# Attention and expert layer on one core: VectorE and ScalarE order of the attention step changed, inverse table summed in SBUF, initial loads recut by need

## The diff under test

The loads are recut: weights of the first product whole, the key weights as one tensor in two halves on two queues, the rows of tiles 0 and 1 apart from the others, the constants in two pieces, the router's weights moved to the other queue. Tiles 2 to 7 are normalised on GpSimd and transposed inside steps 0 and 1. In the attention step VectorE does the first normalization ahead of the router chain, ScalarE does both groups of exponentials ahead of the router's, and TensorE does the matmuls of the inverse table and of the ranks after the query products instead of ahead of the transposes. The inverse table is no longer accumulated in PSUM over all tiles but added to SBUF by VectorE once a tile; its one-hot rows are made by three wide instructions instead of eight.

```diff
                 h = slice(n * g, n * g + n)
                 return sp.dma_start(dst[:, h, :], src[:, h, :])
-            for g in range(2):
-                part(WQR, wqrp, g, 4).then_inc(ld[f"qr{g}"], 16)
-            for g in range(2):
-                part(KCA, kcqT_a, g, 8).then_inc(ld[f"kc{g}"], 16)
-                part(KCB, kcqp_b, g, 4).then_inc(ld[f"kc{g}"], 16)
+            sp.dma_start(WQR[:, :, :], wqrp).then_inc(ld["qr"], 16)
+            sp.dma_start(KC[:, 1, :, :], kc[:, 1, :, :]).then_inc(ld["kc1"], 16)
             for g in range(4):
                 part(WQ, wq, g, 4).then_inc(ld[f"wq{g}"], 16)
             sp.dma_start(KCKV[:, :, :], kckv).then_inc(ld["kckv"], 16)
             for g in range(2):
                 part(WO, woT, g, 8).then_inc(ld[f"wo{g}"], 16)
-            sp.dma_start(RW[:, :, :], rwT).then_inc(ld["router"], 16)
-            sp.dma_start(BI[:, :], bias).then_inc(ld["router"], 16)
             sp.dma_start(WGU[:, :, :, :], wgu).then_inc(ld["wgu"], 16)
             sp.wait_ge(m_done, 4)
...
-
-            gp.wait_ge(ld["kv"], 16)
-            gp.wait_ge(ld["const"], 16)
-            hd = DC // 2
-            for lo in (0, hd):
-                src = hd - lo
-                gp.tensor_tensor(KT1[:, :, lo:lo + hd], KVD[:, :, src:src + hd],
-                                 RS[:, lo:lo + hd].unsqueeze(1).to_broadcast([P, B, hd]), ALU.mult).then_inc(ropa, 1)
+                gp.tensor_tensor(RSTD[:, h], VE[:, h], MH[:, :].to_broadcast([P, h.stop - h.start]), ALU.pow).then_inc(ln_rstd, 1)
+
+            rstd(0, slice(0, FIRST))
+            rstd(1, slice(FIRST, T))
+            gp.wait_ge(ln_rstd, 2)
+            for t in range(FIRST, T):
+                gp.tensor_scalar(XN[:, t, :], X[:, t, :], MV[:, t, 0:1], RSTD[:, t:t + 1],
+                                 ALU.subtract, ALU.mult).then_inc(ln_late, 1)
             gp.wait_ge(ropc, 1)
...
-
-            for g in range(2):
-                part(WKR, wkrb, g, 4).then_inc(ld[f"qr{g}"], 16)
-            for g in range(2):
-                part(X, x, g, 4).then_inc(ld[f"x{g}"], 16)
-            act.dma_start(CN[:, :], const).then_inc(ld["const"], 16)
+            act.dma_start(WKR[:, :, :], wkrb).then_inc(ld["qr"], 16)
+            act.dma_start(KC[:, 0, :, :], kc[:, 0, :, :]).then_inc(ld["kc0"], 16)
+            act.dma_start(X[:, 0:FIRST, :], x[:, 0:FIRST, :]).then_inc(ld["x0"], 16)
+            act.dma_start(CN[:, 0:C_HALF], const[:, 0:C_HALF]).then_inc(ld["const0"], 16)
             act.dma_start(KVD[:, :, :], ctxd).then_inc(ld["kv"], 16)
+            act.dma_start(X[:, FIRST:T, :], x[:, FIRST:T, :]).then_inc(ld["x1"], 16)
+            act.dma_start(RW[:, :, :], rwT).then_inc(ld["router"], 16)
+            act.dma_start(BI[:, :], bias).then_inc(ld["router"], 16)
+            act.dma_start(CN[:, C_HALF:], const[:, C_HALF:]).then_inc(ld["const1"], 16)
             def rotated(g):
...
             for g in range(4):
                 rotated(g)
             for g in range(4):
                 compressed(g)
-            for g in range(4):
+            inputs(0)
+            for g in range(3):
                 absorbed(g)
-                inputs(g)
             act.wait_ge(setup, 2)
             def queries(t, g):
...
             def step(i):
                 xt2(i - 2)
                 exp(i, 0)
+                exp(i, 1)
                 top(i - 2)
-                exp(i, 1)
                 pt(i, 0)
                 queries(i + 1, 0)
                 pt(i, 1)
                 latent(i, 1)
             queries(0, 0)
+            absorbed(3)
             queries(0, 1)
             for i in range(T + 2):
                 step(i)
...
+                for t in some:
                     dve.wait_ge(ln_stats, t + 1)
                     dve.bn_aggr(MV[:, t, :], ST6[:, t, :]).then_inc(ln_aggr, 1)
-                dve.wait_ge(ln_aggr, T // 2 * (u + 1))
-                dve.tensor_scalar(VE[:, half.start:half.stop], MV[:, half.start:half.stop, 1], EPS, None,
+                dve.wait_ge(ln_aggr, some.stop)
+                dve.tensor_scalar(VE[:, some.start:some.stop], MV[:, some.start:some.stop, 1], EPS, None,
                                   ALU.add).then_inc(ln_eps, 1)
-            def normalize(u):
-                dve.wait_ge(ln_rstd, u + 1)
-                for t in range(T // 2 * u, T // 2 * (u + 1)):
-                    dve.tensor_scalar(XN[:, t, :], X[:, t, :], MV[:, t, 0:1], RSTD[:, t:t + 1],
-                                      ALU.subtract, ALU.mult).then_inc(ln_done, 1)
-
-            normalize(0)
+            def inputs(g):
+                dve.wait_ge(xt_done, g + 1)
+                dve.tensor_copy(XNT[:, :, 2 * g * P:(2 * g + 2) * P],
+                                bank[(6, 6, 7, 7)[g]][:, :].rearrange("p (c n) -> p c n", c=IC)).then_inc(xt_evac, 1)
+
+            statistics(0, range(0, FIRST))
+            dve.wait_ge(ln_rstd, 1)
+            for t in range(FIRST):
+                dve.tensor_scalar(XN[:, t, :], X[:, t, :], MV[:, t, 0:1], RSTD[:, t:t + 1],
+                                  ALU.subtract, ALU.mult).then_inc(ln_done, 1)
             dve.wait_ge(ld["kv"], 16)
-            dve.wait_ge(ld["const"], 16)
+            dve.wait_ge(ld["const0"], 16)
+            hd = DC // 2
+            for lo in (0, hd):
+                src = hd - lo
+                dve.tensor_tensor(KT1[:, :, lo:lo + hd], KVD[:, :, src:src + hd],
+                                  RS[:, lo:lo + hd].unsqueeze(1).to_broadcast([P, B, hd]), ALU.mult).then_inc(ropa, 1)
             dve.tensor_tensor(KR[:, :, :], KVD[:, :, :], RC[:, :].unsqueeze(1).to_broadcast([P, B, DC]),
                               ALU.mult).then_inc(ropa, 1)
             dve.wait_ge(ropa, 3)
             dve.tensor_tensor(KR[:, :, :], KR[:, :, :], KT1[:, :, :], ALU.add).then_inc(ropc, 1)
-            normalize(1)
             dve.wait_ge(kvt_done, 1)
             for v in range(2):
                 dve.tensor_copy(KVT[:, :, :].rearrange("p (c v) l -> p v c l", v=2)[:, v, :, :],
...
                     dve.wait_ge(rk, r)
                 dve.wait_ge(rk_done, t + 1)
-                dve.tensor_tensor(RK[:, :], bank[5][:, 0:E], RUN[:, :], ALU.add).then_inc(rk, 1)
+                dve.tensor_tensor(RK[:, :], bank[6][:, D + P:D + P + E], RUN[:, :], ALU.add).then_inc(rk, 1)
                 dve.wait_ge(rk, r + 1)
-                dve.tensor_tensor(RUN[:, :], bank[5][:, E:2 * E], RUN[:, :], ALU.add).then_inc(rk_read, 1)
+                dve.tensor_tensor(RUN[:, :], bank[6][:, D + P + E:D + P + 2 * E], RUN[:, :], ALU.add).then_inc(rk_read, 1)
             def rank_split(t):
...
                     dve.wait_ge(inv_done, t + 1)
+                    dve.tensor_tensor(OHS[:, :, :], IOTAH[:, :].unsqueeze(1).to_broadcast([P, TOPK, P]),
+                                      S4F[:, :].unsqueeze(2).to_broadcast([P, TOPK, P]), ALU.is_equal).then_inc(ohs_done, 1)
+                elif k == 1:
                     dve.wait_ge(ej_done, t + 1)
-                dve.tensor_scalar(OHS[:, k, :], IOTAH[:, :], S4F[:, k:k + 1], None, ALU.is_equal).then_inc(ohs_done, 1)
-                dve.tensor_scalar(VEJ[:, k, :], IOTAH[:, :], EJ4[:, k:k + 1], TOK[:, :],
-                                  ALU.is_equal, ALU.mult).then_inc(ohs_done, 1)
+                    dve.tensor_tensor(VEJ[:, :, :], IOTAH[:, :].unsqueeze(1).to_broadcast([P, TOPK, P]),
+                                      EJ4[:, :].unsqueeze(2).to_broadcast([P, TOPK, P]), ALU.is_equal).then_inc(ohs_done, 1)
+                else:
+                    dve.wait_ge(ohs_done, 3 * t + 2)
+                    dve.tensor_scalar(VEJ[:, :, :], VEJ[:, :, :], TOK[:, :], None, ALU.mult).then_inc(ohs_done, 1)
+
+            def inverse(t):
+                if no_tile(t):
...
+                dve.wait_ge(inv_done, t + 2)
+                dve.wait_ge(inv_read, t)
+                dve.tensor_tensor(INVT[:, :], bank[6][:, D:D + P], INVT[:, :], ALU.add).then_inc(inv_read, 1)
             def rank(t):
                 if no_tile(t):
                     return
                 rank_split(t)
-                for k in range(TOPK):
+                for k in range(3):
                     rank_rows(t, k)
-                dve.wait_ge(ohs_done, 8 * t + 8)
+                dve.wait_ge(ohs_done, 3 * t + 3)
...
                         output_weights(j)
+                norm(i, 0)
                 router(i - 2)
-                norm(i, 0)
                 residual(i - 1)
                 norm(i, 1)
+                if i == 0:
+                    inputs(1)
+                    inputs(2)
+                if i == 1:
+                    inputs(3)
                 norm2(i - 1)
                 weights(i - 2)
                 tally(i - 2)
+                inverse(i - 3)
...
-            dve.wait_ge(casts, 7)
-            dve.wait_ge(ld["router"], 32)
+            dve.wait_ge(casts, 8)
             dve.sem_inc(inv_done, 1)
             for i in range(T):
```

(129 more changed lines are left out.)

21 lines of the change are left out of this document (4 added, 17 removed).

## What the kernel has to compute

```python
# x: (16, 64, 256), ctx: (16, 64, 64), all float32
x = x + attention(layernorm(x), ctx)     # 16 heads, K = 128, D_C = 64, D_CQ = 192, R = 64
#   q_big = (x Wq^T) w_kc_q;  q_r = q_big W_qr;  k_r = rope(ctx) W_kr
#   attn = softmax(q_r k_r^T);  out = ((attn rope(ctx)) w_kc_kv) Wo^T
x = x + experts(layernorm(x))            # 16 experts, top 4, I = 224
#   logits = x router^T + bias; softmax, top 4, weights normalised
#   out_e = (silu(x gate_e) * (x up_e)) down_e, summed over the 4 with their weights
```

## Where the time went without the edit

| what | value |
|---|---|
| median of three runs | 305.25 us |
| the profiled execution: its own time, and its span | 305.76 us, 304.0 us |
| busy over the span: TensorE, VectorE, ScalarE | 247.0, 132.3, 126.7 us |
| DMA until 60 us: bytes, share of the 16 engines in most slices | 21.51 MB, over 90% |
| first query products of tile 0 start | 28.85 us |
| first transposes of tiles 0, 1, 2, 3, 4, 5, 6 start | 39.28, 50.18, 62.11, 73.89, 85.68, 97.47, 109.26 us |
| one step, 85.68 to 97.47: TensorE, VectorE, ScalarE busy | 11.41, 9.43, 8.77 of 11.79 us |
| granted TensorE clock until 120 us, 120 to 140, 140 to 150 | 1.00, 0.74, 0.51 |
| first expert matmul | 156.5 us |

### Profiler output for the unedited kernel

How to read it: one execution, slowest core, us unless ns; L and a number is a source line. 1 busy time by engine, 2 the same in 40 slices (tenths; PEclk the granted TensorE clock), 3 DMA queues, 4 the chain that set the end, 5 groups by cost and what they waited for, 6 DMA issues and landing times.

```text
span 304.0 us, 7421 instructions
## 1 busy us (share of the span) xinstructions
PE 247.0 (81%) x2051; PEld 175.3 (58%) x2052; DVE 132.3 (44%) x505; ACT 126.7 (42%) x513; POOL 116.1 (38%) x101
## 2 busy tenths in 40 slices
PE   8686989999999999672589799989899999998200
PEld 6575777878878887261346455555555555555100
DVE  0652425397787887748613233223223323323100
ACT  1543558768769668300034233233333333333000
POOL 1240000000000000000064687787777777887610
PEclk9999999999999999677589999999999999999855
DMA  7999999920010110100022533544443453455452
GB/s 270 384 415 451 455 347 248 300 69 19 19 39 2 39 36 3 36 7 29 2 75 46 97 64 60 90 79 65 73 78 63 77 89 63 72 92 71 63 91 60
DMA packets 15591, 35.23 MB, mean 116 GB/s; under 512 B 4256, under 2 KB 11424, under 8 KB 14944
## 3 DMA queue, kind: packets, MB, share of 16 engines
q0 software_dynamic: 7776, 11.10, 21.8%
q1 hardware_dynamic: 6928, 21.33, 19.6%
q10 hardware_dynamic: 864, 2.50, 2.2%
HBM read 27.51 MB, written 9.37 MB: 121 GB/s over the span
## 4 chain that ended last, share of the span: by engine, by line
PE 55%; DMA 21%; DVE 12%; issue 5%; ACT 1%; POOL 1%; SPq 1%; POOLq 0%; DVEq 0%
PE bank L1136 14%; DMA XN<-rows,IDX 13%; PE bank L957 9%; PE bank L1160 7%; PE bank L1014 5%; DMA STAGE<-wq 5%; PE bank L1002 3%; PE bank L1125 3%; PE bank L985 3%; PE bank L975 2%; DVE WORK L600 2%; PE bank L1149 2%; DVE WORK L839 1%; PE bank L901 1%; DMA out<-WORK,IDX 1%
## 5 line engine op out<-in xcount | busy, mean ns | idle before, releaser
L1136 PE MATMUL bank<-WGU,XN 128*128 x156 | 67.8, 557 | 0.0
L292 POOL TENSOR_TENSOR RSTD<-VE,MH 128x1 f32<-128x1 f32 x8 | 4.3, 542 | 112.8 <-DVE VE L619 112.8
L320 POOL DMA_INDIRECT XN<-rows,IDX x39 | 38.5, 988 | 13.5 <-issue 7.3
L1160 PE MATMUL bank<-STAGE,CA 112*128 x156 | 40.0, 379 | 0.0
L429 ACT ACTIVATE WORK<-bank,NM 128x64 f32<-128x64 f32 x128 | 38.0, 328 | 2.2 <-DVE NM L590 2.1
L1136 PEld LDWEIGHTS bank<-WGU,XN 128*128 128x128 f32 x156 | 26.4, 189 | 17.4 <-issue 14.6
L329 POOL DMA_INDIRECT out<-WORK,IDX x20 | 31.8, 1590 | 11.1 <-issue 5.3
L829 DVE TENSOR_TENSOR WORK<-WORK,bank 128x224 f32<-128x224 f32 x39 | 15.1, 387 | 45.6 <-ACT WORK L513 45.6
L1014 PE MATMUL bank<-N,WORK 128*128 128x256 f32 x128 | 33.7, 410 | 0.3 <-ACT WORK L365 0.3
L329 POOL DMA_INDIRECT odd<-WORK,IDX x19 | 30.1, 1586 | 8.5 <-issue 8.5
L957 PE MATMUL bank<-XNT,M 128*128 128x128 f32 x256 | 31.1, 275 | 2.6 <-issue 2.6
(11 more groups left out here) (134 smaller groups left out, 331.9 us busy)
## 6 DMA issues: line engine op xcount, KB each, us to landing
WGU<-wgu SPq DMA_DIRECT2D x1, 7168.0 KB, 33.8
STAGE<-wd SPq DMA_DIRECT2D x1, 3584.0 KB, 21.5
STAGE<-wq SPq DMA_DIRECT2D x4, 512.0 KB, 15.3
STAGE<-woT SPq DMA_DIRECT2D x2, 1024.0 KB, 20.4
WORK<-kcqT_a SPq DMA_DIRECT2D x2, 512.0 KB, 9.1
X<-x ACTq DMA_DIRECT2D x2, 512.0 KB, 8.8
odd<-ZERO SPq DMA_DIRECT2D x1, 1024.0 KB, 23.9
out<-X SPq DMA_DIRECT2D x8, 128.0 KB, 1.7
```

The source lines that it names most:

```text
L320: gp.indirect_dma_start(out=XG[:, k, :], out_offset=None, in_=rows, in_offset=bass.IndirectOffsetOnAxis(ap=rows_of, axis=0)).then_inc(gath ...
L1136: last = pe.matmul(bank[2 + j % 2][:, 0:2 * F], XGT[:, j % 2, c, :], WGU[:, bass.ds(e, 1), c, :].rearrange("p a f -> p (a f)"), start=(c = ...
L1160: last = pe.matmul(bank[6 + j % 2][:, 0:D], ACT_T[:, j % 2, c, :], WD[:, bass.ds(e, 1), c, :].rearrange("p a f -> p (a f)"), start=(c == 0 ...
```

## Timing with the edit

The edit cost 3.9% of the run time.

The changed kernel took 316.13 us (median of 4 runs, 315.42 to 317.94) against 304.82 us for the kernel before (4 runs, 302.18 to 305.75): ratio 1.0394, 95% interval 1.0315 to 1.0474. It is slower. The profiled executions are the slowest of each four, 317.94 and 305.75 us; their spans are 316.1 us and 304.0. The kernel before was run again beside the experiments: median 306.32 us over 13 runs (303.04 to 309.53), and 306.46 over 7 beside the last experiment. Three of those 13 runs (308.09, 309.08 and 309.53 us) and one of the second experiment (311.32 us) were in a slower state of the chip and are left out of the ratios.

The account below looks back on a forecast made before the run. Two stages were taken to count: loads and weight products before tile 0, and eight attention steps. Five routed steps cost 15 us, last step 2, tail 1; the start gives back 8, early steps 1: 305.25 + 9 = 314 us, in 306 to 320.

Parts of the forecast that it names:

- A routed step should take 14.5 to 15 us.: Attention steps that also route a tile: 14.5 to 15 us each, against 11.79; five such steps cost 15 us.
- The series from tally to maximum: VectorE in a routed step: tally 0.4, inverse sum 0.3, rank split 1.35, wide rows about 1.6, counter 0.4 us.
- The second pause: Routed step, router chain between the two normalizations: the second transposes wait about 1.4 us more.
- The start gives back 8.: Loads and weight products before tile 0: query products start near 20 instead of 28.85 us, about 8 us earlier.
- The early steps lose no time and may each gain.: Early attention steps: none loses, each may gain the 0.39 us pause before the transposes; 1 us in the sum.
- The last step about 2, the tail about 1.: Last attention step and the tail after it: they cost about 2 and about 1 us more.
- The rival: Routed steps lose under 1 us, loads give 8, time ends at 301 us; faster by over 0.5% had chance 0.13.

Follow-up runs that it names:

- the last experiment: The changed kernel with rows of tiles 0 and 1, first constants and context rows ahead of the first half of the key weights on ScalarE's queue; 325.46 us, ratio 1.0597.
- the second experiment: The changed kernel with the router chain ahead of the first normalization and the inverse and rank matmuls ahead of the first transposes again; 305.19 us, ratio 1.0002.

## Afterwards

### Why the prediction was right, and which terms were off

The outcome, its rough size and the main cause were right: 314 us was forecast, 9 over the kernel before; 316.13 was measured, 11.3 over. That the sum came so near is partly luck, as terms missed by up to 6.7 us and offset each other.

**Main cause.** From tile 2 to tile 7 TensorE computes the ranks behind the two groups of query products instead of ahead of the first transposes. VectorE's tally (the running count of rows per expert), inverse sum, rank split and one-hot rows, 3.47 us, then stand in series ahead of the maximum, and so ahead of the exponentials and of the first transposes, which come 1.40 us late. Besides, VectorE runs the router chain between its two normalizations instead of while it waits for the exponentials, so the second transposes come 1.27 us late. A step takes 14.20 us instead of 11.79 with the same work in it. With the router chain put back alone the step took 12.85 us and the kernel 309.38; with the rank and inverse matmuls put back as well, 11.79 and 305.19, level with before (ratio 1.0002, interval 0.9958 to 1.0045). With these matmuls late as the only change to the kernel before, the step took 12.97 to 13.16 us and the kernel 313.85.

**"A routed step should take 14.5 to 15 us."** It took 14.20: 2.41 us more instead of some 3, for five steps about 11.6 instead of 15 (the step from tile 2 to 3 took 13.71). The forecast let the first transposes come 1.5 us later; they waited 1.40 us where 0.39 stood before, so 1.0 more. The series from tally to maximum had been summed to 4.05 us and measured 3.47, which is this difference. The second pause was put at 1.4 us and measured 1.27. The remaining 0.1 us is TensorE's work.

**"The start gives back 8."** This is the term that failed. It was 1.30 us. The forecast put the first query products near 20 us, as fewer bytes stand ahead of wq, the router's loads no longer hold TensorE and tile 0 no longer waits for six other tiles. It had no term for the inputs, which now stand behind 768 KB of key weights on ScalarE's queue. The rows of tiles 0 and 1 landed at 14.3 us instead of 9.3, the context rows at 19.0, and the rotation of the context, now wholly on VectorE, ended at 22.7. TensorE waited 2.63 and 1.35 us for them. After the first of these pauses its granted clock was 0.50 from 17.3 to 20.4 us: four transposes took 1.09 us instead of 0.66, and 64 products with wq took 3.07 us, where 64 took 2.08 at the full clock in the kernel with the inputs first. That is an estimated 1.4 us. Together these are about the 5.5 us by which the query products (25.48 us) missed the forecast 20.

They did start 3.4 us earlier than before (28.85), but the last products with wq (1.1 us) and a pause of 0.70 us for ScalarE's copy of M now lie between their two groups, and the scores of tile 0 came only 1.30 us earlier (31.29 against 32.59). This account is read from the trace. The run that was to test it, with the inputs ahead of the key weights, could not: the key weights then landed at 18.3 us instead of 10.7 and the kernel took 325.46 us. What it does show is that the order of this queue is no free gain. While both load queues had work, they moved nearly equal numbers of packets: from 10 to 14 us in the changed kernel ScalarE's 230 with 0.32 MB, SyncE's 235 with 0.87, so loads in small packets hold up what stands behind them.

**"The early steps lose no time and may each gain."** The step of tile 0 grew by 0.87 us, in which the transposes of the later inputs are done; the next gained 0.46. Together 0.4 lost instead of 1 gained.

**"The last step about 2, the tail about 1."** From the first transposes of tile 7 to the expert loop the changed kernel took 34.23 us against 33.88, so 0.35 instead of 3. From tile 7's first to its second transposes it took 3.71 us against 2.18, so 1.53 more, and most of that was won back before the loop.

The errors offset each other. The start gave 6.7 us less than forecast and the early steps 1.4 less; the routed steps cost 3.4 us less and the tail 2.7 less. The expert loop took 1.1 us more, which the forecast did not have (9 + 6.7 + 1.4 - 3.4 - 2.7 + 1.1 is the 12.1 us between the two spans). That lies within the 148.2 to 150.9 us that this loop took in kernels that leave it alone, and its cause stays open.

The rival, that the wide comparisons and VectorE's idle stretch absorb the moved work, fell: the idle stretch lies behind the maximum, and the moved work stands ahead of it. With eight narrow rows in place of the wide instructions the step was 0.12 us longer, 14.32 us. What the new order of normalization and router would cost with the ranks left early was not tried. It is not all loss: ahead of tile 2 the changed kernel had no pause before the first transposes, against 0.73 us with the router chain put back, and a pause of 1.26 us before the second ones, against none.

### What to carry to other kernels

When a small product moves within one engine's program, follow its reader: here 0.5 us of matmuls, moved behind some 5 us of others in TensorE's order, put 3.5 us of another engine's work on the path to the next tile's transposes. An engine busy for 9.7 of 14.2 us can still set the step, and its work belongs into the stretch where it waits (here for the exponentials), not ahead of what others wait for. When loads are recut, note for each stage which load it waits for last, and what stands ahead of that one on its own queue, in packets and their size and not in bytes alone.

### What the runs showed of the hardware that was not expected

Two load queues that both had work moved nearly equal numbers of packets in a stretch, whatever their size (in the changed kernel 166 and 167 from 6 to 10 us, 235 and 230 from 10 to 14), so the bytes of SyncE's and ScalarE's queue went 51 to 49 in the first stretch and 73 to 27 in the second. The first half of the key weights landed at 18.3 us instead of 10.7 when three loads of 896 KB together were put ahead of it on its queue.

With the inputs put ahead of the key weights TensorE stood still for 8.58 us, and its granted clock was 0.77 from 15 to 30 us, a mean of the two levels, 1.2 and 2.4 GHz: groups of four 64-column matmuls began every 0.21 us until 21.6 us and every 0.12 us after that. After its later pause of 2.90 us the clock was 0.50 again from 32.4 to 35.2 us. In the changed kernel a pause of 2.63 us was followed by 0.50 from 17.3 to 20.4 us, while pauses of 2.29 us (before 15.67) and 2.62 us (before 28.85) in the kernel before left it at 1.00. With pauses of 1.40 and 1.27 us in every routed step, the changed kernel stayed at 1.00 from 60 to 120 us.
